# First layer reordered, the context in three passes, and the neighbour search two batches ahead of the gather

**Profiler page.** How to read it: one execution, slowest core, us unless ns; L and a number is a source line. 1 busy time by engine, 2 the same in 40 slices (tenths; PEclk the granted TensorE clock), 3 DMA queues, 4 the chain that set the end, 5 groups by cost and what they waited for, 6 DMA issues and landing times.

```text
span 805.1 us, 19934 instructions
## 1 busy us (share of the span) xinstructions
PE 620.8 (77%) x7375; PEld 267.9 (33%) x7375; DVE 735.7 (91%) x1721; ACT 665.5 (83%) x774; POOL 464.2 (58%) x272
## 2 busy tenths in 40 slices
PE   1576768776877778887878888788878759999598
PEld 0221213454542233332323333233333224444243
DVE  6979999999874799999999999999999999999852
ACT  3898986443569999999999899999999978999711
POOL 3000006160329999999999999999999960000000
PEclk9975678796759999999999899999999999999879
DMA  6343453000423315050432505043150524650001
GB/s 220 119 163 142 148 186 124 2 3 39 172 84 137 144 75 216 3 217 31 191 132 86 218 3 217 30 191 143 75 216 3 217 105 168 238 216 2 27 1 52
DMA packets 20060, 95.80 MB, mean 119 GB/s; under 512 B 7573, under 2 KB 12705, under 8 KB 15882
## 3 DMA queue, kind: packets, MB, share of 16 engines
q1 hardware_dynamic: 19978, 94.59, 30.4%
HBM read 90.13 MB, written 2.88 MB: 116 GB/s over the span
## 4 chain that ended last, share of the span: by engine, by line
DVE 33%; PE 23%; ACT 15%; issue 13%; POOL 10%; DMA 2%; SPq 1%; DVEq 1%; POOLq 0%; ACTq 0%
PE psG L1444 11%; POOL hot L579 10%; DVE idx L684 9%; DVE val L679 8%; ACT hot L1102 8%; DVE left L681 6%; ACT junk L1152 4%; PE psG L1488 4%; PE psK L1216 3%; DVE xnT L858 3%; DVE gst L855 1%; DMA pts_dram<-hot 1%; SPq L348 1%; DVE st L629 1%; ACT spread L983 1%
## 5 line engine op out<-in xcount | busy, mean ns | idle before, releaser
L1444 PE MATMUL psG<-hot,fcur 128*32 128x512 bf16 x6144 | 379.5, 395 | 91.5 <-ACT hot L1102 52.6
L579 POOL TENSOR_SCALAR hot<-spread,stepb 128x2048 uint8<-128x2048 f16 x216 | 421.9, 1977 | 15.2 <-DMA fcur<-feat 15.2
L1102 ACT ACTIVATE hot<-spread,stepb 128x2048 uint8<-128x2048 f16 x200 | 388.4, 1994 | 1.1 <-POOL hot L570 1.1
L1444 PEld LDWEIGHTS psG<-hot,fcur 128*32 128x32 bf16 x6144 | 156.8, 99 | 315.0 <-issue 68.9
L684 DVE FIND_INDEX8 idx<-val,key 128x8 uint32<-128x512 f32 x256 | 170.6, 686 | 0.0
L679 DVE MAX8 val<-left 128x8 f32<-128x512 f32 x192 | 122.7, 681 | 0.0
L858 DVE TENSOR_REDUCE xnT<-psG 128x512 f32 (+1 forms) x128 | 86.9, 679 | 20.2 <-ACT junk L1152 20.1
L681 DVE MATCH_REPLACE8 left<-val,left 128x512 f32<-128x512 f32 x128 | 85.6, 677 | 0.0
L1216 PE MATMUL psK<-pts 4*128 4x512 f32 x128 | 71.6, 682 | 18.1 <-DMA pts<-pts_dram 18.0
L845 DVE TENSOR_SCALAR hot<-spread,pos 128x2048 bf16<-128x2048 f16 x96 | 66.3, 747 | 0.1
L526 POOL COPY spread<-wkv 128x512 f32<-128x512 f32 x1 | 0.6, 609 | 113.1 <-DMA hot<-in_L_attn_Wo 113.1
(11 more groups left out here) (257 smaller groups left out, 565.0 us busy)
## 6 DMA issues: line engine op xcount, KB each, us to landing
spread<-idx_dram SPq DMA_DIRECT2D x16, 4096.0 KB, 11.8
spread<-in_ctx SPq DMA_DIRECT2D x16, 1024.0 KB, 4.8
fcur<-feat SPq DMA_DIRECT2D x16, 96.0 KB, 13.1
x<-in_x SPq DMA_DIRECT2D x1, 1024.0 KB, 5.4
hot<-in_L_attn_Wo SPq DMA_DIRECT2D x1, 1024.0 KB
hot<-in_L_attn_mask SPq DMA_DIRECT2D x1, 1024.0 KB, 5.8
hot<-in_L_attn_weight SPq DMA_DIRECT2D x1, 1024.0 KB, 8.1
key<-max_dram SPq DMA_DIRECT2D x16, 64.0 KB, 2.0
```

The source lines that it names most:

```text
L579: pool.tensor_scalar(low_bytes(i % 2, m), spread[:, slot, RG * D * i:RG * D * (i + 1)], SAT, stepb[:, m:m + 1], ALU.mult, ALU.add).then_in ...
L1102: act.activation(low_bytes(i % 2, m), spread[:, slot, RG * D * i:RG * D * (i + 1)], ACT.Identity, bias=stepb[:, m:m + 1], scale=SAT).then_ ...
L1444: mm = pe.matmul(psG[F * j:F * j + F, i % 4, :], fcur[:, slot, part, m, :], hot[:, i % 2, m, D * j:D * j + D], start=(part == 0 and m == O ...
```

**Timings so far.**

| what | value |
|---|---|
| time, median of 3 (lowest to highest) | 806.96 us (805.78 to 807.13) |
| the profiled execution: its own time | 807.1 us |
| the profiled execution: its span | 805.1 us |
| PE / DVE / ACT / POOL busy, share of the span | 77% / 91% / 83% / 58% |
| HBM, mean over the span | 116 GB/s |
| an index list's store (32 KB), issue to landing | 1.5 us |
| a context matrix's load (1 MB), issue to landing | 4.8 us |

**Computes.**

```python
def fake_quant(x, scale, zp):
    q = jnp.clip(jnp.round(x / s + z), 0.0, 255.0)
    return (q - z) * s
x = x + jnp.matmul(fake_quant(layernorm(x), ...), fake_quant(ctx_4096, ...))   # layer 0, first
x = x + attention(layernorm(x)); x = x + experts(layernorm(x))
# layer 1, first: xyz = ctx_4096, feat = layernorm(x)
idx = top_k(-pairwise(xyz[:, 0:2, :]), 32)
g = jnp.take_along_axis(feat, idx_flat[:, None, :], axis=2)
x = x + max over 32 neighbours of relu(batchnorm(einsum(g, W) + b))
x = x + sparse_matmul(layernorm(x)); x = x + ei_matmul(layernorm(x))
```

**Modification.**

`LAG` goes from 4 to 2. The first layer searches half a batch per tile, so batches 0 and 1 in all; nothing is searched in attention and experts; the gather loop searches the batch two ahead, beside 14 of its 16 batches. The second half of the next batch's index list is turned and stored while the present batch is gathered, and only then loaded. In the first layer GpSimd takes the rounding pass of every context matrix and the centring pass of the odd ones; ScalarE keeps scaling, and the centring of the even ones. The clamp moves from the centring to the rounding pass. The quantisation of x goes to and fro between ScalarE and VectorE, tile by tile. Its transposes are double-buffered, the weight preparation moves between the tiles, the first-layer loops are unrolled, and the five scale loads are issued by ScalarE.

```diff
-LAG = 4
+LAG = 2
...
-HOT_BEFORE = {0: 0, 3: 1, 6: 2, 8: 3}
+SEARCHED = (0, 3, 6, 8, STEPS)
...
+            def next_tile(t, pieces):
+                for j in pieces:
+                    sp.wait_ge(ctx_up[j % 2], t * 2 + j // 2 + 1)
                     load_ctx(t + 1, j)
...
+            def stage(g, slot, found, points):
+                hold(sp, g_mm, g * NG * MT + 2 * MT)
+                if found:
+                    store_idx(g + 1)
+                load_idx(g + 1, (slot + 1) % 2)
+                if points:
+                    load_pts(g + 4)
+            for slot in range(2):
+                stage(slot, slot, slot > 0, True)
+            with sp.Fori(1, LAST // 2 - 1) as pair:
+                for slot in range(2):
+                    stage(pair * 2 + slot, slot, True, True)
+            for slot in range(2):
+                stage(LAST - 2 + slot, slot, True, False)
...
+            store_max(0, B - JB)
+            sp.wait_ge(g_mm, (B - 2) * NG * MT + 2 * MT)
+            store_idx(B - 1)
+            load_idx(B - 1, (B - 1) % 2)
...
+            def round_ctx(t, j):
+                pool.wait_ge(ctx_scaled, t * JB + (j + 1))
+                pool.tensor_scalar(raw[:, j], raw[:, j], QMAX, ROUND, ALU.min, ALU.add).then_inc(ctx_rounded, 1)
+            def centre_ctx(t, j):
+                pool.wait_ge(ctx_rounded, t * JB + (j + 1))
+                pool.wait_ge(ctx_mm, t * JB + (j + 1))
+                pool.tensor_scalar(q2[:, j % 2], raw[:, j], -1.0, ROUND + QMAX, ALU.mult, ALU.add).then_inc(ctx_up[1], 1)
+            def round_context(t):
+                round_ctx(t, 1)
+                round_ctx(t, 2)
+                centre_ctx(t, 1)
+                round_ctx(t, 3)
+                if t < NT - 1:
+                    round_ctx(t + 1, 0)
+                centre_ctx(t, 3)
+            round_ctx(0, 0)
+            for t in range(NT - 1):
+                round_context(t)
             pool.wait_ge(wt_sb, 3)
             pool.wait_ge(ld["attn"], 16 * (8 + KC))
...
+            round_context(NT - 1)
...
+            def clamp_and_round(t):
+                dve.wait_ge(q1_scaled, t + 1)
+                dve.tensor_scalar(xn[:, t, :], xn[:, t, :], QMAX, ROUND, ALU.min, ALU.add).then_inc(q1_round, 1)
+            for t in range(NT):
+                stats(0, t)
+            for t in range(NT + 1):
+                if t < NT:
+                    normalise(0, t)
+                if t:
+                    clamp_and_round(t - 1)
+            dve.wait_ge(q1_up, NT)
             link(dve.tensor_scalar(rowterm[:, :], rowsum[:, :], qc[:, 11:12], qc[:, 10:11], ALU.mult, ALU.add))
...
-            with dve.Fori(0, NT) as t:
-                for half in range(2):
-                    for k in range(STEPS):
-                        search_step(t, half, k)
+            for t in range(NT):
+                for k in range(STEPS):
+                    search_step(t // 2, t % 2, k)
...
-            def first_search(half, k0, k1):
-                for k in range(k0, k1):
-                    search_step(LAG, half, k)
...
-                        if first_ones and not slot:
-                            if LEFT + i < STEPS:
-                                first_search(1, LEFT + i, LEFT + i + 1)
-                            continue
-                        at = sorted(HOT_BEFORE)
-                        for k in range(at[first], (at + [STEPS])[first + 1]):
+                        for k in range(SEARCHED[first], SEARCHED[first + 1]):
                             search_step(g + (slot + LAG), half, k)
...
-            def round_ctx(t, j):
-                act.wait_ge(ctx_scaled, t * JB + (j + 1))
-                act.activation(raw[:, j], raw[:, j], ACT.Identity, bias=qc[:, 2:3]).then_inc(ctx_rounded, 1)
...
+                act.activation(q2[:, j % 2], raw[:, j], ACT.Identity, bias=qc[:, 3:4], scale=-1.0).then_inc(ctx_up[0], 1)
...
+            def scale_x(t):
+                act.wait_ge(xn_up[0], t + 1)
+                act.activation(xn[:, t, :], xn[:, t, :], ACT.Relu, bias=sc[:, 1:2], scale=qc[:, 0:1]).then_inc(q1_scaled, 1)
+            def centre_x(t):
+                act.wait_ge(q1_round, t + 1)
+                act.activation(q1[:, t, :], xn[:, t, :], ACT.Identity, bias=qc[:, 4:5],
+                               accum_out=rowsum[:, t:t + 1]).then_inc(q1_up, 1)
+            def turned_x(t):
+                act.wait_ge(q1t_ps, t + 1)
+                act.activation(q1T[:, t % 2].rearrange("p c n -> p (c n)"), psM[:, 0:D // 2].bitcast(BF16), ACT.Copy).then_inc(q1t_sb, 1)
...
+            def first_layer(t):
+                for j in (1, 2, 3, 4):
+                    for stage, k in ((scale_ctx, j + 2), (centre_ctx, j)):
+                        if stage == centre_ctx and j % 2:
+                            continue
+                        if k < JB:
+                            stage(t, k)
+                        elif t < NT - 1:
+                            stage(t + 1, k - JB)
+                    if j == 1 and t == 0:
+                        first_keys(2)
+                        first_keys(3)
+                    elif j == 1:
+                        float_idx((t - 1) // 2, (t - 1) % 2)
+                        next_keys((t - 1) // 2, (t - 1) % 2)
+                    if j == 2 and t == 1:
+                        turned_weights()
+                    if j == 2 and t == 2:
+                        query_bias()
+                    if j == 3 and t:
+                        copy_idx((t - 1) // 2, (t - 1) % 2)
+                    if j == 3 and t == 2:
+                        query_weight()
+                    if j == 3 and t < NT - 1:
+                        turned_x(t + 1)
...
+                        found = slot if first_ones else not (last and slot)
+                        if i == 0 and found:
+                            bring(g + (slot + 1), 1, not last)
+                        if i == NG // 2 - 1 and found:
+                            copy_idx(g + (slot + 1), 1)
+                        if i == NG // 2 and not last:
+                            bring(g + (slot + LAG), 0, more_keys or not slot)
+                        if i == NG - 1 and not last:
+                            copy_idx(g + (slot + LAG), 0)
...
+            def first_layer(t):
+                for j in range(JB):
+                    if t and j == 1:
+                        distances((t - 1) // 2 + 1, (t - 1) % 2)
+                    if t and j == 3:
+                        turn_idx((t - 1) // 2, (t - 1) % 2)
+                    if t == 1 and j == 2:
+                        turn_weights()
+                    if t == 2 and j == 2:
+                        query_bias()
+                    if t == 2 and j == 3:
                         query_weight()
-                    distances(t + 1, half)
-                    turn_idx(t, half)
-            with pe.Fori(0, NT - 1) as t:
-                first_layer(t, False)
-            first_layer(NT - 1, True)
+                    if t < NT - 1 and j == 3:
+                        turn_x(t + 1)
+                    if t == NT - 1 and j in (1, 2):
+                        value_weight(j - 1)
+                    if t == NT - 1 and j == 3:
+                        value_bias(0)
+                    pe.wait_ge(ctx_up[j % 2], t * 2 + j // 2 + 1)
+                    if j == 0:
+                        pe.wait_ge(q1t_sb, t + 1)
+                        pe.wait_ge(fin1, t * 2 + 1)
+                    rows = slice(S * j, S * j + S)
+                    for c in range(KC):
+                        pe.matmul(psG[rows, 0, :], q1T[:, t % 2, c, S * j:S * j + S], q2[:, j % 2, c, :], start=(c == 0), stop=(c == KC - 1))
+                        i = pe.matmul(psG[rows, 1, :], ones16[:, :], q2[:, j % 2, c, :], start=(c == 0), stop=(c == KC - 1))
+                    i.then_inc(ctx_mm, 1)
...
+            def stage(g, slot, found, more, last=False):
                 for half in range(2):
                     at = NG // 2 * half
-                    gather(b - LAG, slot, range(at, at + 2), False)
-                    if half:
-                        turn_idx(b, 0)
-                    elif not first:
-                        turn_idx(b - 1, 1)
-                    gather(b - LAG, slot, range(at + 2, at + 4), False)
-                    if not last:
-                        distances(b + 1, half)
+                    gather(g + slot, slot, range(at, at + 2), last)
+                    if half == 0 and found:
+                        turn_idx(g + (slot + 1), 1)
+                    if half == 1 and not last:
+                        turn_idx(g + (slot + LAG), 0)
+                    gather(g + slot, slot, range(at + 2, at + 3), last)
+                    if more:
+                        distances(g + (slot + LAG + 1), half)
+                    gather(g + slot, slot, range(at + 3, at + 4), last)
             pe.wait_ge(idx_ld, 32)
             for slot in range(2):
```

(222 more changed lines are left out.)

99 lines of the change are left out of this document (23 added, 76 removed).

**Effect.** Slower: a run takes 4.8% more time than it did.

The change made the kernel slower: 846.21 us against 807.05 us, each the median of 4 runs, a ratio of 1.0482 (95% interval 1.0454 to 1.051). The profiled execution took 845.27 us, with a span of 843.5 us.

A forecast was written before the change was run, and what follows sets the result against it. It took the first layer to be bound by VectorE before the change and by TensorE after it. Its sum was 807 - 46 (first layer) - 5 (attention and experts) + 24 + 1 + 5 (gather loop) = 786 us, range 774 to 801.

The forecast's parts named there:

- GpSimd's context passes, about 12 us per tile: First layer: GpSimd gains six context passes per tile, priced like its one-hot blocks at 1.98 us each, 12 us per tile.
- The first layer 46 us shorter, at TensorE's pace of 20 us per tile: First layer: TensorE becomes the limit, about 20 us per tile, ending near 106 us instead of 152.6.
- The halved search: First layer: 22 search operations of about 0.67 us plus 2.3 us of finishing, some 17 us of VectorE per tile.
- Batch 4's search out of attention and experts, 5 us: Attention and experts: removing batch 4's search gives another 5 us, as most of its operations filled waits.
- The gather loop, 24 + 1 + 5 = 30 us dearer: Gather loop: two more dear batches 24 us, a whole search in the first batch 1, batch 15's stall about 5.
- two more batches with a search beside them: Gather loop: batches with a search take 35.3 us, those without 23.3; two more of the dear kind cost 24 us.
- a whole search in the first batch: Gather loop: the first batch, now with a whole search beside it, adds 1 us.
- a stall for the last index list: Gather loop: batch 15's list, stored only during short batch 14, loads some 27 us after 14 began; stall about 5 us.
- The way to a slower kernel that it named, an index load late in every batch: Gather loop: 3 us delay in each of 14 batches would bring about 828 us; chance of slower overall 0.09.

**Why the prediction was wrong.**

The prediction was 786 us (774 to 801), 21 us faster than before; measured were 846.21 us, 39 us slower. One step failed, the price of GpSimd's work in the first layer, and on it hung the term that carried the gain.

**The cause.** In the changed kernel GpSimd rounds every context matrix with one instruction that takes a minimum with 255 and adds 2^23. That pass took 7.08 us for 128x2048 elements, 16 times. With the minimum exchanged for a multiplication by 1.0, which leaves the upper clamp out, and nothing else changed it took 1.90 us, the first layer's last update came at 110.3 us of the span instead of 165.1, and the kernel took 797.15 us instead of 846.21, now faster than the kernel before (ratio 0.9884, 0.9846 to 0.9922). The minimum behind the addition cost as much as before it (7.09 us, 842.95 us in a single run); add followed by multiply was as quick as multiply followed by add (1.90 us, 791.43 us in a single run). So it is the minimum on GpSimd, not the type written, the writing in place, the order, or VectorE's work beside it. On VectorE the same pair of operations on 128x512 elements took 0.43 us in the changed kernel.

**GpSimd's context passes, about 12 us per tile: wrong, and this is the step that failed.** The prediction priced six passes like the one-hot blocks that GpSimd wrote in the kernel before, 1.98 us for the same width. These are multiply and add. For the two centring passes, also multiply and add, the price held (1.90 us). For the four rounding passes it was short by 5.1 us each: 32.1 us per tile instead of 12, and 128.5 us for the layer. So not TensorE but GpSimd set the pace, busy for 135.4 of 141.0 us, with TensorE waiting 56.4 us for it. The Trainium skill, "GPSIMD Engine Reference", section "Engine selection", calls one-input operations on GpSimd "roughly line-rate", in its row on elementwise add, multiply and maximum. The 1.90 us of multiply and add for 2048 elements (0.93 ns each) agree with that. The 7.08 us with a minimum (3.46 ns each) are far from it, and for this pair the measurement decides.

**The first layer 46 us shorter, at TensorE's pace of 20 us per tile: wrong as measured, and near in size but not in its reason once the pass is quick.** With add and multiply in the rounding pass the last update came at 110.7 us instead of 151.9, 41 us earlier, and the steps between the tiles' last updates, from 50.5 to 110.7 us, are 20.1 us each. But TensorE did not fill them. In that kernel it was busy for 48.0 of the 60 us from 50 to 110 us and stood 13.1 us for the even matrices that ScalarE centres:

```profile
50.00:110.00 60.00, 48.04 (x166) 18.69 (x167) 49.66 (x118) 39.98 (x39) 38.86 (x23) 0.83 0.60 211
PE psG L1349 <- ACT spread L984: 13.1, 4, 4.7
```

The prediction had its 20 us from 89.6 us of TensorE's time less 8. In the changed kernel TensorE's time was less by 19 (70.4 us, at a granted clock of 0.77 against 0.76). With the quick pass a tile's 20.1 us were some 16 of TensorE's work and 4 of its wait for ScalarE, so that the same number came out is partly luck. The halved search alone did bring VectorE down from 121.0 to 67.2 us; it had nothing to show for it, since the limit had moved to GpSimd.

**Batch 4's search out of attention and experts, 5 us: right.** The stretch took 76.7 us instead of 83.3, 6.6 us less, where 20.2 us of search operations had been taken out; most had filled waits, as the prediction had it.

**The gather loop, 24 + 1 + 5 = 30 us dearer: right in mechanism, and 32.2 us measured.** The terms are two more batches with a search beside them, a whole search in the first batch, and a stall for the last index list. Fourteen batches with a search take 35.6 us each, where twelve took 35.7 us each counted from the first gather matmul. That makes some 23 us for the two more. The two batches without a search took 55.5 us, where two of the four before took 46.4, so 9 us more, of which the stall is 4. The last index list was late as foreseen: it was stored at 754.8 us, the index load behind it was issued at 756.4 and the feature load behind that landed at 770.0, and ScalarE and VectorE stood 4.0 and 4.3 us for it. The lines of the kernel after (timeline: start, us, instruction, idle before and its releaser):

```profile
754.80 0.34 SPq L380 DMA_DIRECT2D idx_dram<-idxT  x1
756.37 0.34 SPq L384 DMA_DIRECT2D spread<-idx_dram  x1
...
769.99 2.01 ACT L1134 ACTIVATE hot<-spread,stepb 128x2048 uint8<-128x2048 f16 x1 [4.02 <-DMA fcur<-feat]
769.99 2.08 DVE L847 TENSOR_SCALAR hot<-spread,pos 128x2048 bf16<-128x2048 f16 x3 [4.29 <-DMA fcur<-feat]
```

**The way to a slower kernel that it named, an index load late in every batch: it did not happen.** Batches with a search came every 35.6 us, and GpSimd waited for a load only once, 14.9 us ahead of its first block, as before (15.2 us). The kernel was slower for a reason that the prediction had no rival for.

So the profiled span grew by 38.4 us = 13.2 (first layer) - 6.6 (attention and experts) + 32.2 (gather loop) - 0.4 (the rest). The gather loop's dearer batches are a real and foreseen price of the shorter look-ahead in all kernels that were run (553.6 to 554.8 us against 521.5). What decides the sign is whether the first layer, with the few us of attention and experts, pays for it. It does with the rounding pass at 1.90 us on GpSimd (41 us gained), though no run had the pass at this price and the clamp too. It does not with the pass on ScalarE (18 + 7 us gained, 814.72 us against 808.21), and least of all with it at 7.08 us, where the first layer loses 13.

**What to carry to other kernels.**

When work moves to another engine, take its price from a row of that engine with the same arithmetic operations, not just the same width and kind of instruction; where no such row exists, time one instance first. Moving a load off the full engine brings only what the next one allows, so the sum of the receiving engine must be made with its worst credible price: here four of six passes at 7.1 us turned a 12 us share of a 20 us tile into 32 us. A clamp is better kept off GpSimd where another engine has a pass to fold it into: ScalarE's centring pass took 1.99 us with it in the kernel before (a Relu of the negated value) and 2.00 us without it in the changed one. The changed kernel with its clamp moved in this way was not run.

**What the hardware showed that was not expected.**

- GpSimd's tensor-scalar instruction with a minimum in either place took 7.08 to 7.09 us for 128x2048 float32 elements, without it 1.90 us: 3.7 times. Its 16 instances lay between 7079 and 7107 ns in the changed kernel, so what ran beside them made no difference that shows.
- Not every slow row of GpSimd has a minimum in it: the multiplication of 128x512 uint8 elements by a per-partition factor into float32, with no second operation, took 1.57 us, 3.1 ns per element, in the changed kernel and 1.56 us before. What makes that one dear was not tried. It stood in the trace of the kernel before, and should have warned against one price for all of GpSimd's passes.
- With the same instructions in attention and experts, the profiled execution with multiply and add in the rounding pass took 81.0 us there at a granted clock of 0.76, and the one with add and multiply 76.9 us at 0.84. In the 20 us from 132 us of the span the clock was 0.66 in the first and 0.95 in the second (means over stretches at 1.2 and at 2.4 GHz), TensorE busy for 18.3 and 14.3 us: 4 us of a kernel's time for which no edit in that stretch accounts.
